# A recommendation tower on one core: one-hot picks regrouped, tile 0 gathered whole, V's gathers moved ahead of tile 1's

## The chip, the core and the metric
The kernel runs on one core of a Trainium2 chip. TensorE (PE) multiplies matrices, VectorE (DVE) and ScalarE (ACT) do elementwise work, GpSimd (POOL) issues the indirect DMAs, SyncE (SP) the plain ones. The metric is the time of one launch in device microseconds. Lower is better.

## The reference, cut to what matters
26 fields are looked up in tables for 1024 rows; two layers of products of fields follow, summed over the embedding, and then a small MLP.
```python
e = jnp.stack([tbl_f[ids[:, f]] for f in range(26)], axis=1)          # (1024, 26, 32)
x1 = jnp.einsum('bik,bjk,hij->bhk', e, e, W1) + b1[None, :, None]     # h = 128
x2 = jnp.einsum('bik,bjk,hij->bhk', x1, e, W2) + b2[None, :, None]
z = jnp.sum(jnp.concatenate([x1, x2], axis=1), axis=-1)               # (1024, 256)
h = jnp.concatenate([z, dense_ctx], axis=1)                           # 16 dense columns
h = jnp.maximum(h @ W_top1 + b_top1, 0.0)                             # 512
h = jnp.maximum(h @ W_top2 + b_top2, 0.0)                             # 256
y = h @ W_top3
```
Six of the tables (fields 4, 6, 13, 14, 24, 25) have 1000 rows, the others 1250 to 125000.

## The kernel before
**Tiles.** The batch is cut into 8 tiles of 128 rows. x2 is never formed: z is linear in the products of three fields, so the kernel multiplies pairs of fields (`prod`, up to 128 rows) with single fields (`mov`) summed over the embedding (`T`), and T with a matrix `V` that W1 and W2 give.

**Start.** PE makes `U` from w1f and w2 in 24 steps (L757 to L767); ACT copies each result to `scratch` (L708 to L715), SP writes it to DRAM (`udram`, 30 DMAs, L336). Eight V steps (L877 to L896) need small["w1a"], to which DVE adds w1b (L486). V is then completed by six indirect DMAs that add rows of udram (`gather_v`, L381), the second three each after its first. DVE multiplies V with factors (L606, v_ready).

**Gathers.** POOL issues one indirect DMA for each field of a tile (`gather_fields`, L365, issued on L368): 20 fields a tile, in three groups. It begins with tile 0 and ten fields of tile 1, waits for udram and the V steps (L397 to L401), then V, six fields, V again, four fields, and from then on tile after tile (L406). `gather_tile` waits for the tile's ids (L375), which SP loads in its loop behind the previous tile's exchange of T rows (`spread`, L341 to L357), and for emb_ready (L377), the last transpose of the tile two before it.

**Picks.** The six small tables aren't gathered. DVE splits them into three bf16 parts (L426 to L434) and makes one-hots: `make_hot` compares the ids of four tiles with `numbers`, one instruction for each of 8 slices (L436). PE multiplies one-hots and parts (L772), DVE adds the parts (`add_parts` L444, `add_later` L454) into prow, and `picked_rows` copies a tile's into its rows (L522). `pick` does tiles 0 to 3 ahead of V's steps, two passes of three fields. `pick_later` does tiles 4 to 7 in three passes of two fields, while PE works on tiles 1 to 3.

**A tile.** DVE: `turn` transposes a group (L509), `products` fills prod (L527). Tiles 0 and 1 go by halves (L588), the rest by groups (L581). ACT: `fill_mov` (L624) and `take_t`, which copies each bank of T out of PSUM (L638); the latter begins for tile 0 only after dense_ready (L730), because `singles` holds the dense inputs that `split_dense` (L466) reads. PE: `make_t` in 16 groups of 4 matmuls over four banks (L800), `make_z` (L822), `make_z1` after the exchange through DRAM (L835), `mlp` (L845), and `top3` inside the next tile's make_t (L869). Tiles 4 to 7 are a loop of two turns on PE (L915).

The order on each engine is written out by hand and by semaphores; there is no planner.

## Time and profile before
| | |
|---|---|
| median of 3 runs | 419.74 us (417.48, 419.74, 436.72) |
| profiled execution | 420.33 us, span 418.5 us |
| busy share of PE, DVE, ACT, POOL | 66%, 40%, 44%, 45% |
| mean granted clock of TensorE | 0.82 |

The profiled execution's own time is 0.6 us above the median. The span is the time from the first to the last instruction on the core; 1.8 us lie around it. The highest run is 4% above the other two.

### The profile page before, as it was taken

To read this page: it belongs to the slowest core of one execution; us is meant where nothing else is said; L and a number is where in the kernel's file an instruction comes from. 1 tells how busy PE (TensorE), PEld (TensorE's weight loads), DVE (VectorE), ACT (ScalarE), POOL (GpSimd) and SP (SyncE) were. 2 spreads that over 40 slices of the span, in tenths; PEclk is the share of its full clock that TensorE was granted. 3 is DMA by queue.
4 is the path that set the end of the run, shared out by engine and by line. 5 is a ranking of instruction groups with operands and counts; after the bars stand their busy time and mean duration, and the time that the engine had idled before them with its cause. 6 is when DMAs were issued, how large, how long until landed. Compare 5 with 4: busy or idle time off the path is not lost.

```text
span 418.5 us, 6461 instructions
## 1 busy us (share of the span) xinstructions
PE 274.4 (66%) x2324; PEld 240.7 (58%) x2324; DVE 166.3 (40%) x610; ACT 182.4 (44%) x555; POOL 186.4 (45%) x170
## 2 busy tenths in 40 slices
PE   3990669667931088841985288733985169888986
PEld 1460539566920078731974188622983169788985
DVE  2999493079400039504590049000570026346000
ACT  5640068344810036501754034412842057694952
POOL 5887618878877602874047600772027700000000
PEclk9997698689965579955798569955899559999999
DMA  8977709750000010000100001000000001001000
GB/s 291 360 189 184 273 2 184 139 98 17 9 14 13 13 24 5 9 13 9 19 12 14 13 2 25 13 14 6 10 20 13 14 2 21 3 0 23 1 16 7
DMA packets 20620, 21.89 MB, mean 52 GB/s; under 512 B 4854, under 2 KB 18828, under 8 KB 19957
## 3 DMA queue, kind: packets, MB, share of 16 engines
q1 hardware_dynamic: 14611, 15.02, 12.2%
q0 software_dynamic: 5984, 6.56, 8.6%
q8 instruction: 14, 0.23, 0.2%
q14 instruction: 9, 0.07, 0.1%
q10 hardware_dynamic: 2, 0.00, 0.0%
HBM read 16.11 MB, written 5.46 MB: 52 GB/s over the span
## 4 chain that ended last, share of the span: by engine, by line
PE 24%; ACT 19%; another core or an unknown queue 17%; issue 15%; DMA 11%; DVE 11%; SPq 1%; ACTq 0%; DVEq 0%
PE tps L815 10%; DMA across<-cross 6%; ACT mov L633 5%; PE mps L772 4%; DMA cross<-T 4%; DVE T L439 3%; ACT singles L663 3%; ACT T L655 3%; ACT T L658 3%; PE tps L855 2%; PE zps L831 2%; ACT T L659 2%; ACT T L656 2%; DMA numbers<-in_numbers 2%
## 5 line engine op out<-in xcount | busy, mean ns | idle before, releaser
L368 POOL DMA_INDIRECT rows<-in_tbl,idx x160 | 176.1, 1100 | 136.4 <-DMA idx<-in_ids 68.9
L815 PE MATMUL tps<-mov,prod 128*121 128x108 f32 (+1 forms) x1024 | 119.1, 276 | 61.1 <-issue 43.0
L815 PEld LDWEIGHTS tps<-mov,prod 128*121 128x121 f32 (+1 forms) x1024 | 111.2, 190 | 70.0 <-issue 49.3
L831 PE MATMUL zps<-T,V 121*128 121x128 f32 (+1 forms) x480 | 56.9, 280 | 7.3 <-issue 7.3
L831 PEld LDWEIGHTS zps<-T,V 121*128 121x128 f32 (+1 forms) x480 | 55.7, 196 | 8.0 <-issue 8.0
L655 ACT COPY T<-tps 121x272 f32<-121x272 f32 x64 | 24.6, 384 | 81.7 <-remote 68.5
L633 ACT COPY mov<-emb 32x256 f32<-32x256 f32 (+1 forms) x128 | 50.4, 394 | 9.3 <-DVE emb L519 8.0
L564 DVE TENSOR_TENSOR prod<-emb 128x208 f32<-128x208 f32 (+2 forms) x48 | 14.4, 299 | 95.4 <-PE tps L815 94.4
L658 ACT COPY T<-tps 64x224 f32<-64x224 f32 x64 | 21.6, 337 | 49.7 <-remote 47.7
L772 PE MATMUL mps<-parts,weights 128*128 128x96 bf16 x128 | 15.1, 256 | 38.2 <-issue 38.2
L541 DVE TENSOR_TENSOR prod<-emb 128x480 f32<-128x480 f32 (+3 forms) x80 | 39.0, 520 | 0.0
L459 DVE TENSOR_REDUCE prow<-mps 128x128 f32<-128x384 f32 x6 | 3.1, 553 | 87.1 <-PE mps L772 68.8
L772 PEld LDWEIGHTS mps<-parts,weights 128*128 128x128 bf16 x128 | 9.9, 123 | 43.1 <-issue 43.1
L549 DVE TENSOR_TENSOR prod<-emb 128x32 f32<-128x32 f32 (+3 forms) x192 | 26.4, 194 | 0.0
L765 PE MATMUL tps<-weights 128*128 128x512 f32 (+3 forms) x48 | 19.5, 570 | 7.2 <-DMA weights<-in_w 7.2
L672 ACT ACTIVATE z<-zps,cin_bk 128x128 f32<-128x128 f32 x16 | 5.8, 367 | 40.3 <-PE zps L831 22.3
L663 ACT COPY singles<-tps 13x208 f32<-13x208 f32 x64 | 20.8, 324 | 0.7
L765 PEld LDWEIGHTS tps<-weights 128*128 128x128 f32 (+1 forms) x48 | 8.7, 198 | 17.8 <-issue 17.8
L656 ACT COPY T<-tps 64x160 f32<-64x160 f32 x64 | 18.2, 284 | 0.0
L855 PE MATMUL tps<-z,top 128*128 128x128 f32 x128 | 15.7, 276 | 1.7 <-ACT z L672 1.7
L719 ACT COPY V<-tps 121x512 f32<-121x512 f32 (+2 forms) x8 | 4.5, 559 | 27.4 <-PE tps L893 26.8
L713 ACT COPY scratch<-tps 128x512 f32<-128x512 f32 (+3 forms) x24 | 11.3, 507 | 11.1 <-PE tps L765 8.6
(75 smaller groups left out, 265.1 us busy)
## 6 DMA issues: line engine op xcount, KB each, us to landing
udram<-scratch SPq DMA_DIRECT2D x22, 169.0 KB
rows<-in_tbl,idx POOLq DMA_INDIRECT x160
weights<-in_w SPq DMA_DIRECT2D x2, 832.0 KB, 8.5
prod<-in_pids SPq DMA_DIRECT2D x1, 1536.0 KB
ids_later<-in_pids SPq DMA_DIRECT2D x1, 1536.0 KB
top<-in_top SPq DMA_DIRECT2D x1, 1028.0 KB
singles<-in_dense SPq DMA_DIRECT2D x1, 770.0 KB
V<-in_picked SPq DMA_DIRECT2D x1, 768.0 KB
```

The lines of the kernel that those rows point to most:

```text
L368: nc.gpsimd.indirect_dma_start(out=rows[par][:, f * K:(f + 1) * K], out_offset=None, in_=tables[FIELDS[f]], in_offset=bass.IndirectOffsetO ...
L541: return nc.vector.tensor_tensor(q[:, :, row:row + np_ * width].rearrange("p u (a b) -> p u a b", b=width)[:, :, :, b0:b0 + nq], e[:, :, p ...
L549: nc.vector.tensor_tensor(q[:, :, row:row + w], e[:, :, p0 + p:p0 + p + 1].to_broadcast([P, U_HALF, w]), e[:, :, p0 + p + 1:p0 + np_], ALU ...
L633: last = nc.scalar.copy(mov[h][g * K:(g + 1) * K, :, g, 1 + f0:1 + f1], emb[par][g * K:(g + 1) * K, h * U_HALF:(h + 1) * U_HALF, f0:f1])
L655: nc.scalar.copy(into(T[par][0:RN[0], 0:T0N, :]), full[0:RN[0], 10:, :, :])
L656: last = nc.scalar.copy(into(T[par][0:LOW, TC1:TC1 + 10, :]), full[0:LOW, 0:10, :, :])
L658: nc.scalar.copy(into(T[par][LOW:P, TC1:TC1 + T1N, :]), full[0:LOW, 4:, :, :])
L663: last = nc.scalar.copy(into(X1), full[LOW:LOW + HALF, 1:1 + HALF, :, :])
L765: nc.tensor.matmul(tps[n % 4][0:r1 - r0, 0:nq * H], w1f[:, g * HALF * F + r0:g * HALF * F + r1], w2[:, first:first + nq * H], start=True, ...
L772: last = nc.tensor.matmul(ps, slots[half][field][:, s, t * P:(t + 1) * P], parts[:, field * SLICES + s, :, :], start=(s == 0), stop=(s == ...
L815: last = nc.tensor.matmul(tps[bk][0:RN[c], v * w:(v + 1) * w], prod[h][:, u, R0[c]:R0[c] + RN[c]], mov[h][:, u, :, M0[c]:M0[c] + MN[c]], s ...
L831: last = nc.tensor.matmul(zps[1][:, 0:P], V[0:rn, v:v + H], T[par][0:rn, c * TC1 + b, :], start=(c == 0 and b == 0), stop=(c == 1 and b == ...
```

## The change
One-hots: `numbers` is copied to a PSUM bank (`cps`), and one tensor_tensor makes all eight slices of a field, with the ids broadcast over the slices and the numbers over the ids. Tile 0's six small fields are gathered like the others, ahead of the rest, so that picks are needed for tiles 1 to 7 only: passes 0 to 2 of two fields for tiles 1 to 4, passes 3 to 5 for tiles 5 to 7. Passes 0 and 1 stand after V's steps and before make_t(0), pass 2 between make_t(0) and make_z(0), passes 3 to 5 with tiles 1 to 3. DVE makes the one-hots of passes 0 and 1 ahead of tile 0, those of pass 2 after it, in `weights`, and `split_dense` follows there. w1a is added before the one-hots. V's gathers follow tile 0's; all fields of tile 1 come behind V's first pass (8) or second (12). In PSUM, z uses zps and wps, h2 one bank (mps) whose two halves are finished one after the other with one signal, and picks use wps and mps. The ids of the later tiles are loaded after the U writes, into `scratch`.
```diff
-TRIPLE = 3
-PASSES = NPICK // TRIPLE
 PAIR = 2
-LATER = NPICK // PAIR
-
-FIRST_V, SECOND_V = 16, 22
-HOT_TILES = TILES // 2
+FIRST, LATER = range(1, 5), range(5, TILES)
+PASSES = 2 * NPICK // PAIR
+
+FIRST_V = NPICK + 8
...
+        HOT = [SLICES * len(tiles) * P // 2 for tiles in (FIRST, LATER)]
+        IDS = [NPICK * len(tiles) * P for tiles in (FIRST, LATER)]
+
+        def hots(x, late, n):
+            at = n * HOT[late]
+            return x[:, at:at + HOT[late]].bitcast(BF16).rearrange("p (s b) -> p s b", s=SLICES)
...
+        slots = [[hots(x, 0, n) for x in (*t_flat, weights) for n in range(PAIR)],
+                 [hots(x, 1, n) for x in (scratch, weights, scratch) for n in range(PAIR)]]
+        late_at = PAIR * HOT[1]
+        ids_hot = [sb("ids_first", [P, IDS[0]], I32)[:], scratch[:, late_at:late_at + IDS[1]].bitcast(I32)]
...
+        zps, wps, mps, cps = (bank(name) for name in ("zps", "wps", "mps", "cps"))
+        pick_banks = (wps, mps)
...
+            for b in range(4):
+                sp.wait_ge(u_written[b], 16 * WRITES[b])
+            sp.dma_start(ids_hot[1], io["pids1"].to_broadcast([P, IDS[1]])).then_inc(ids_loaded[1], 16)
...
+            pool.wait_ge(idx_loaded[0], 16)
+            for f in range(NPICK):
+                nc.gpsimd.indirect_dma_start(
+                    out=rows[0][:, f * K:(f + 1) * K], out_offset=None, in_=tables[FIELDS[f]],
+                    in_offset=bass.IndirectOffsetOnAxis(ap=idx[0][:, f:f + 1], axis=0),
+                ).then_inc(first_gathered, 16)
             gather_tile(0, 0)
             pool.wait_ge(idx_loaded[1], 16)
-            gather_fields(1, range(NPICK, FIRST_V))
...
             gather_v(0)
-            gather_fields(1, range(FIRST_V, SECOND_V))
+            gather_fields(1, range(NPICK, FIRST_V))
             gather_v(1)
-            gather_fields(1, range(SECOND_V, F))
+            gather_fields(1, range(FIRST_V, F))
...
-            def make_hot(half, n):
-
-                for s in range(SLICES):
-                    last = nc.vector.tensor_scalar(
-                        slots[half][n][:, s, :], ids_hot[half][:, n * HALF_B:(n + 1) * HALF_B],
-                        numbers[:, s:s + 1], None, ALU.is_equal)
-                last.then_inc(hot_ready, 1)
...
+            nc.vector.tensor_copy(cps[:, 0:SLICES], numbers[:]).then_inc(table_step, 1)
+            dve.wait_ge(small_loaded, 16)
+            nc.vector.tensor_tensor(small["w1a"], small["w1a"], small["w1b"], ALU.add).then_inc(w1r_ready, 1)
+            dve.wait_ge(table_step, 6)
+
+            def make_hots(i):
+
+
+                late = i >= PASSES // 2
+                n = len(LATER if late else FIRST) * P
+                for f in range(i % 3 * PAIR, (i % 3 + 1) * PAIR):
+                    nc.vector.tensor_tensor(
+                        slots[late][f], ids_hot[late][:, f * n:(f + 1) * n].unsqueeze(1).to_broadcast([P, SLICES, n]),
+                        cps[:, 0:SLICES].unsqueeze(2).to_broadcast([P, SLICES, n]), ALU.is_equal).then_inc(hot_ready, 1)
+
+            def add_parts(i):
+
+                tiles = LATER if i >= PASSES // 2 else FIRST
+                w, at = PAIR * K, i % 3 * PAIR * K
+                dve.wait_ge(pick_full, i + 1)
+                for k in range(2):
+                    t0, t1 = tiles[2 * k], min(tiles[2 * k] + 2, tiles[-1] + 1)
                     last = nc.vector.tensor_reduce(
-                        prow[:, t, m * w:(m + 1) * w].rearrange("b (f k) -> b f k", k=K),
-                        hps[t][:, 0:3 * w].rearrange("b (f s k) -> b f k s", s=3, k=K), mybir.AxisListType.X, ALU.add)
-                    last.then_inc(hot_rows, 1)
-
-            def add_later(m):
-
-                dve.wait_ge(later_full, m + 1)
-                for bk in range(2):
-                    w = PAIR * K
-                    last = nc.vector.tensor_reduce(
-                        prow[:, HOT_TILES + 2 * bk:HOT_TILES + 2 * bk + 2, m * w:(m + 1) * w].rearrange(
-                            "b t (f k) -> b t f k", k=K),
-                        mps[bk][:, 0:2 * 3 * w].rearrange("b (t f s k) -> b t f k s", f=PAIR, s=3, k=K),
+                        prow[:, t0:t1, at:at + w].rearrange("b t (f k) -> b t f k", k=K),
+                        pick_banks[k][:, 0:(t1 - t0) * 3 * w].rearrange("b (t f s k) -> b t f k s", f=PAIR, s=3, k=K),
                         mybir.AxisListType.X, ALU.add)
-                last.then_inc(later_rows, 1)
+                last.then_inc(pick_rows, 1)
...
             dve.wait_ge(ids_loaded[0], 16)
-            for n in range(NPICK):
-                make_hot(0, n)
-
-            dve.wait_ge(small_loaded, 16)
-            nc.vector.tensor_tensor(small["w1a"], small["w1a"], small["w1b"], ALU.add).then_inc(w1r_ready, 1)
+            make_hots(0)
+            make_hots(1)
...
-            split_dense()
-            for m in range(PASSES):
-                add_parts(m)
             for n in range(2):
                 nc.vector.memset(prod[n][:, :, PAD0:SINGLE0], 0.0)
                 last = nc.vector.memset(prod[n][:, :, NS - 1:NS], 1.0)
             last.then_inc(preset, 1)
+            add_parts(0)
...
-                dve.wait_ge(hot_rows, PASSES * HOT_TILES)
-                picked_rows(par, par)
...
+            dve.wait_ge(first_gathered, 16 * NPICK)
+            dve.sem_inc(picked_in[0], 1)
             tile_by_halves(0)
+            add_parts(1)
+
+            dve.wait_ge(pre_free, PRE)
+            make_hots(2)
+            split_dense()
...
+            add_parts(2)
+            dve.wait_ge(pick_rows, 3)
+            picked_rows(1, 1)
             tile_by_halves(1)
 
 
             dve.wait_ge(ids_loaded[1], 16)
-            for m in range(LATER):
-                if m > 0:
-                    tile((m + 1) // 2, (m + 1) % 2)
-                for n in range(m * PAIR, (m + 1) * PAIR):
-                    make_hot(1, n)
-                add_later(m)
-            dve.wait_ge(later_rows, LATER)
+            for i in range(PASSES // 2, PASSES):
+                n = i - PASSES // 2 + 1
+                if n > 1:
+                    tile(n // 2, n % 2)
+                make_hots(i)
+                add_parts(i)
+            dve.wait_ge(pick_rows, PASSES)
...
-            def pick():
-
-                for m in range(PASSES):
-
-                    pe.wait_ge(hot_ready, (m + 1) * TRIPLE)
-                    for t in range(HOT_TILES):
-                        if m:
-                            pe.wait_ge(hot_rows, (m - 1) * HOT_TILES + t + 1)
-                        for f in range(TRIPLE):
-                            last = pick_one(hps[t][:, f * 3 * K:(f + 1) * 3 * K], 0, m * TRIPLE + f, t)
-                        last.then_inc(hot_full[t], 1)
-
-            def pick_later(m):
-
-
-                pe.wait_ge(hot_ready, NPICK + (m + 1) * PAIR)
-                for t in range(HOT_TILES):
+            def pick(i):
+
+
+                late = i >= PASSES // 2
+                pe.wait_ge(hot_ready, (i + 1) * PAIR)
+                if i > 0:
+                    pe.wait_ge(pick_rows, i)
+                for t in range(len(LATER if late else FIRST)):
                     for f in range(PAIR):
-                        at = (t % 2 * PAIR + f) * 3 * K
-                        last = pick_one(mps[t // 2][:, at:at + 3 * K], 1, m * PAIR + f, t)
-                last.then_inc(later_full, 1)
-
-            pick()
+                        field, at = i % 3 * PAIR + f, (t % 2 * PAIR + f) * 3 * K
+                        for s in range(SLICES):
+                            last = nc.tensor.matmul(
+                                pick_banks[t // 2][:, at:at + 3 * K], slots[late][field][:, s, t * P:(t + 1) * P],
+                                parts[:, field * SLICES + s, :, :], start=(s == 0), stop=(s == SLICES - 1))
+                last.then_inc(pick_full, 1)
...
                     if h == 1 and later is not None:
-                        pick_later(later)
+                        pe.wait_ge(h_ready, 7 * before + 7)
+                        pick(later)
...
-                for k in range(4):
-
-                    pe.wait_ge(h_ready, 7 * n + k + 1)
-                    for m in range(2):
+                for m in range(2):
+                    for k in range(4):
+
+                        pe.wait_ge(h_ready, 7 * n + k + 1)
                         w = k * N2 + m * P
-                        last = nc.tensor.matmul(mps[m][:, 0:P], small["top2"][:, w:w + P], h1[:, k, :],
+                        last = nc.tensor.matmul(mps[:, m * P:(m + 1) * P], small["top2"][:, w:w + P], h1[:, k, :],
                                                 start=(k == 0), stop=(k == 3))
-                        if k == 3:
-                            last.then_inc(h_full, 1)
+                last.then_inc(h_full, 1)
...
+            pick(0)
+            pick(1)
             make_t(0)
+            pick(2)
             pe.wait_ge(zw_ready, 2)
             make_z(0, 0)
-
             pe.wait_ge(dense_ready, 1)
             pe.wait_ge(top_loaded, 16)
+            pe.wait_ge(pick_rows, 3)
             mlp(0, 0)
             make_t(1, 0)
-            pick_later(0)
+            pe.wait_ge(h_ready, 7)
+            pick(3)
             make_z(1, 1)
-            pe.wait_ge(later_rows, 1)
+            pe.wait_ge(pick_rows, 4)
             mlp(1, 1)
-            for n in range(2, LATER + 1):
-                make_t(n, n - 1, n - 1)
+            for n in (2, 3):
+                make_t(n, n - 1, n + 2)
                 make_z(n, n % 2)
-                pe.wait_ge(later_rows, n)
+                pe.wait_ge(pick_rows, n + 3)
                 mlp(n, n % 2)
...
```

## Rows read from the trace of the kernel before

**Rows 1.** Windows: us; busy us (instructions) of PE, PEld, DVE, ACT, POOL; PEclk; DMA share; GB/s.
```profile
115.00:149.00 34.00, 6.87 (x37) 4.09 (x38) 0.00 (x0) 2.87 (x10) 22.31 (x24) 0.54 0.07 12
...
149.00:164.00 15.00, 14.68 (x145) 14.47 (x144) 11.12 (x48) 6.58 (x20) 0.00 (x0) 0.90 0.10 18
...
318.00:339.50 21.50, 4.80 (x18) 3.09 (x17) 0.00 (x0) 2.47 (x9) 13.20 (x14) 0.61 0.07 11
...
366.00:392.00 26.00, 23.14 (x228) 22.64 (x229) 11.35 (x54) 19.30 (x63) 0.00 (x0) 1.00 0.05 10
```
**Rows 2.** Timeline of POOL: start us, us, engine, line, operation, out<-in, count [idle before].
```profile
28.98 1.28 POOL L368 DMA_INDIRECT rows<-in_tbl,idx  x1 [0.30 <-issue]
...
60.75 1.89 POOL L387 DMA_INDIRECT V<-udram,vidx  x1 [10.70 <-ACT V L719]
...
97.44 3.34 POOL L368 DMA_INDIRECT rows<-in_tbl,idx  x1 [0.30 <-issue]
...
104.14 5.24 POOL L368 DMA_INDIRECT rows<-in_tbl,idx  x1 [0.30 <-issue]
...
143.38 0.94 POOL L368 DMA_INDIRECT rows<-in_tbl,idx  x1 [0.30 <-issue]
...
168.06 4.84 POOL L368 DMA_INDIRECT rows<-in_tbl,idx  x1 [0.30 <-issue]
...
193.19 0.94 POOL L368 DMA_INDIRECT rows<-in_tbl,idx  x1 [0.30 <-issue]
...
334.30 0.94 POOL L368 DMA_INDIRECT rows<-in_tbl,idx  x1 [0.30 <-issue]
```
**Rows 3.** Timeline of PE.
```profile
26.52 2.20 PE L772 MATMUL zps<-parts,T 128*128 128x96 bf16 x48
...
52.61 2.80 PE L893 MATMUL tps<-weights,small 128*121 128x512 f32 x6
...
87.63 8.39 PE L831 MATMUL zps<-T,V 121*128 121x128 f32 x60 [3.85 <-issue]
...
149.22 3.33 PE L772 MATMUL mps<-parts,weights 128*128 128x96 bf16 x43 [0.46 <-issue]
...
198.09 5.54 PE L815 MATMUL tps<-mov,prod 128*121 128x108 f32 x32 [6.05 <-ACT T L656]
...
339.53 5.72 PE L815 MATMUL tps<-mov,prod 128*121 128x108 f32 x40 [0.38 <-ACT T L656]
```
**Rows 4.** Timeline of DVE.
```profile
15.80 12.75 DVE L439 TENSOR_SCALAR T<-prod,numbers 128x512 bf16<-128x512 int32 x32
...
34.80 0.42 DVE L486 TENSOR_TENSOR small<-small 128x256 f32<-128x256 f32 x1
...
37.68 0.69 DVE L472 CAST h<-singles 128x1024 bf16<-128x1024 f32 x1
...
44.03 0.81 DVE L449 TENSOR_REDUCE prow<-zps 128x96 f32<-128x288 f32 x2
...
53.31 0.25 DVE L524 COPY rows<-prow 128x192 f32<-128x192 f32 x1
...
84.14 2.29 DVE L606 TENSOR_TENSOR V<-V,small 121x2048 f32<-121x2048 f32 x1 [17.88 <-DMA V<-udram,vidx]
...
88.04 2.03 DVE L606 TENSOR_TENSOR V<-V,small 128x1792 f32<-128x1792 f32 x1 [1.61 <-DMA V<-udram,vidx]
...
102.84 6.41 DVE L439 TENSOR_SCALAR weights<-ids_later,numbers 128x512 bf16<-128x512 int32 x16
```
**Rows 5.** Timeline of ACT.
```profile
59.48 0.48 ACT L719 COPY V<-tps 128x384 f32<-128x384 f32 x1 [0.33 <-PE tps L885]
...
66.39 0.39 ACT L655 COPY T<-tps 121x272 f32<-121x272 f32 x1
...
77.21 0.39 ACT L655 COPY T<-tps 121x272 f32<-121x272 f32 x1 [3.43 <-remote]
```
**Rows 6.** Timeline of SP.
```profile
13.30 26.76 SPq L336 DMA_DIRECT2D udram<-scratch  x30
```

More of the change, by code:

```diff
@@ L244, in build @@
         tps = [bank(f"tps{n}") for n in range(4)]
-        zps = [bank(f"zps{n}") for n in range(2)]
-        mps = [bank(f"mps{n}") for n in range(2)]
-        hps = zps + mps
+        zps, wps, mps, cps = (bank(name) for name in ("zps", "wps", "mps", "cps"))
+        pick_banks = (wps, mps)
         udram = nc.dram_tensor("udram", [(UROWS + 1) * F, H], F32, kind="Internal").ap()
@@ L255, in build @@
         hot_ready = sem("hot_ready")
-        hot_full = [sem(f"hot_full{n}") for n in range(HOT_TILES)]
-        hot_rows = sem("hot_rows")
-        later_full = sem("later_full")
-        later_rows = sem("later_rows")
+        pick_full = sem("pick_full")
+        pick_rows = sem("pick_rows")
+        first_gathered = sem("first_gathered")
         idx_loaded = [sem(f"idx_loaded{n}") for n in range(2)]
@@ L671, in take_z @@
                     act.wait_ge(z_full, 2 * n + (k + 1))
-                    nc.scalar.activation(z[:, s, :], zps[s][:, 0:P], ACT.Identity,
+                    nc.scalar.activation(z[:, s, :], (wps, zps)[s][:, 0:P], ACT.Identity,
                                          bias=cin_bk[:, s:s + 1]).then_inc(z_ready, 1)
@@ L681, in take_h2 @@
             def take_h2(n):
+                act.wait_ge(h_full, 6 * n + 5)
                 for s in range(2):
-                    act.wait_ge(h_full, 7 * n + (s + 5))
-                    nc.scalar.activation(h2[:, s, :], mps[s][:, 0:P], ACT.Relu,
+                    nc.scalar.activation(h2[:, s, :], mps[:, s * P:(s + 1) * P], ACT.Relu,
                                          bias=small["b_top2"][:, s:s + 1]).then_inc(h_ready, 1)
             def take_y(n):
-                act.wait_ge(h_full, 7 * n + 7)
-                nc.scalar.copy(y[:, bass.ds(n * P, P)], zps[0][0:1, 0:P]).then_inc(h_ready, 1)
+                act.wait_ge(h_full, 6 * n + 6)
+                nc.scalar.copy(y[:, bass.ds(n * P, P)], wps[0:1, 0:P]).then_inc(h_ready, 1)
             def rest(n, following):
@@ L872, in top3 @@
                     pe.wait_ge(h_ready, 7 * n + k + 5)
-                    last = nc.tensor.matmul(zps[0][0:1, 0:P], small["top3"][:, k:k + 1], h2[:, k, :],
+                    last = nc.tensor.matmul(wps[0:1, 0:P], small["top3"][:, k:k + 1], h2[:, k, :],
                                             start=(k == 0), stop=(k == 1))
@@ L885, in _ @@
                     last = nc.tensor.matmul(tps[bk][LOW:P, 0:nb * H], lhs, w2[:, 14 * H:17 * H], start=True, stop=True)
-                elif c == 0 and b == 12:
-                    nc.tensor.matmul(tps[bk][0:VROWS[0], 0:H], small["w1a"][:, 0:VROWS[0]], w2[:, 25 * H:26 * H],
-                                     start=True, stop=True)
-                    last = nc.tensor.matmul(tps[bk][0:VROWS[0], H:4 * H], small["w1a"][:, 0:VROWS[0]], w2[:, 0:3 * H],
-                                            start=True, stop=True)
                 else:
@@ L973 @@
     arrays["numbers"] = np.arange(P * SLICES, dtype=np.float32).reshape(P, SLICES)
-    arrays["pids"] = a["ids"][:, list(PICKED)].T.reshape(NPICK, 2, -1).transpose(1, 0, 2).reshape(2, -1)
-    for f in FIELDS[NPICK:]:
+    for n, tiles in enumerate((FIRST, LATER)):
+        arrays[f"pids{n}"] = a["ids"][tiles[0] * P:(tiles[-1] + 1) * P, list(PICKED)].T.reshape(1, -1)
+    for f in range(F):
         arrays[f"tbl_{f}"] = a[f"tbl_{f}"]
@@ L984 @@
     out = nc.dram_tensor("out", (B, 1), F32, kind="ExternalOutput").ap()
-    build(nc, aps, [aps.get(f"tbl_{f}") for f in range(F)], out)
+    build(nc, aps, [aps[f"tbl_{f}"] for f in range(F)], out)
     r = run_bass_kernel_spmd(nc, [maps], core_ids=[0])
```

41 lines of the change are left out of this document (10 added, 31 removed).

## The prediction
> **What bounds the kernel now.** I read the windows first, because the busy shares (PE 66%, POOL 45%, DVE 40%) hide the pattern. In two windows like 115 to 149 us and 318 to 339.5 us, PE issues 37 and 18 matmuls while POOL is busy gathering and DVE does nothing; in 149 to 164 us, with POOL silent, PE issues 145 in 15 us; and from 366 us on, when no gather is left, a whole tile takes 26 us [rows 1]. So PE has the work, the operands and mostly no semaphore to wait for ("issue" in the chain), yet goes slowly while POOL issues one gather after the other. The same shows in the chain: each starved stretch ends about 4 us after POOL's last gather of the burst. The bursts end at 144.3, 194.1 and 335.2 us [rows 2]; PE is fast again at 149.2, 198.1 and 339.5 [rows 3]. Two more bursts, not shown, behave alike: five in five. Tiles 1 to 5 therefore take about 48 us, of which the gathers (20 x (0.94 + 0.30) = 25 us) are half, and the end of each burst is what counts.
>
> The exceptions matter. PE ran 60 matmuls without a gap from 87.6 us although POOL was gathering [rows 3]. Around it POOL was held up: 3.34 us for one gather at 97.4, 5.24 us at 104.1 [rows 2]. The last one ends at 109.38, 0.13 us after DVE's sixteen one-hot instructions (102.84 + 6.41 = 109.25) [rows 2, 4]; the 4.84 us at 168.1 is the same event at the next one-hots. During the first one-hots a gather takes 1.28 instead of 0.94 us [rows 2]. My reading: starvation needs several microseconds of undisturbed gathers, and DVE's one-hots disturb them.
>
> **The start, step by step.** Now DVE works from 15.8 to 34.8 us on one-hots, and only then adds w1a, on which the V steps wait [rows 4].
>
> One-hots: the new form is one instruction of 8 x 512 elements, with one operand in PSUM. The two V products give the rate: (2.29 - 2.03) us / 256 elements = 1.0 ns [rows 4]; 4096 elements cost 2.29 + 2048 x 1.04 ns = 4.42 us. Four stand ahead of tile 0: 17.7 us (in the old form four fields took 13 us, all six 19.2). So DVE again reaches about 35 us. If w1a's weights land by about 17 us, w1a is ready then instead of at 35.2; bound above: they were there at 34.8, since DVE did not wait. I take 17, because numbers, issued 2 us earlier, were there at 9.3. The copy to PSUM costs 0.1 us. For the later tiles an instruction has 3072 elements, 3.36 us, 6.7 us a pair against 6.41 us: nothing to win on DVE itself.
>
> V steps: six matmuls of 512 columns take 2.8 us [rows 3]; all steps with their copies ended at 59.96, 7.4 us after they began [rows 3, 5]. They now follow the U steps, 27 to 35 us. U's writes are issued by SP until 40.1 us [rows 6]; with some 3 us to land, that is 43 us. POOL issues 26 gathers first (at 1.24 us each it is done at 40; at 1.58 at 45). V's gathers start at 43.5 instead of 60.75 us [rows 2], 17 us earlier. What hides behind this: top's load and the later ids go through the DMA queues at the same time, and the second V pass waits for the first to land. Three gathers of 2.1 us, eight of 1.25, three of 1.9: V is issued at 65.7, before at 80.
>
> DVE and ACT: tile 0's products need no picks now, but stand behind add_parts(0), thus behind pick(0) on PE (some 64 matmuls; 48 took 2.2 us [rows 3], so 3 to 5 us) at 40 us. By halves a tile costs 12.8 us (from V's product's end at 90.07 to 102.84 [rows 4]). So 54 us. Then come add_parts(1) (1 us), make_hots(2) (8.8 us) and split_dense (37.68 to 44.03, 6.35 us [rows 4]): 70.3 us. ACT's take_t(0) still waits for dense_ready. It began at 66.39 us [rows 5]; now at 70 to 76. This is **the wait that replaces the old one**: 14 us of the start gained on the products are lost again, and tile 0's T is 4 to 10 us later. pick(2) (3 to 5 us) now stands between make_t(0) and make_z(0) on PE, and tile 1's products wait for add_parts(2) behind it.
>
> **What the gathers do then.** POOL has 12 gathers for tile 1 and 40 for tiles 2 and 3 in one row after 65.7 us: 65 us, plus some 5 us of holdups by V's products and tile 1's: 135.5 us against 144.3 us. PE would be free at 139.5. But between the V products (over at 80 us) and tile 1's products nothing on DVE holds POOL up, and the block at the one-hots is gone. PE begins pick(2) at about 82 us. I expect it to be starved from about 86 us, somewhere between pick(2) and make_z(0). Behind it at 139.5 us lie: half of make_z(0) (8.4 us whole [rows 3]) 4, mlp(0) 7.8 (96.0 to 103.8), make_t(1) 11.5, pick(3) 2.5 (48 instead of 64 groups): 165.5. Before, pick_later(0) ended at 149.22 + 3.33 = 152.6 us [rows 3]. That is 12.9 us late. If PE is stopped early enough to stop POOL too (tile 3's gathers wait for tile 1's turn), the sum gives 14 instead.
>
> Then the change gives back: tile 4's burst, 164.5 to 194.1, loses the 4.84 us gather, -4.9 us (4.84 - 0.94 there, and 1.0 on its first two, which took 1.83 and 1.11); two later passes with 16 groups fewer, and PE's code standing otherwise to the bursts (some 90 instructions fewer before the loop, each starved stretch begins that much later in the work), 0 to -10, I take -4. The order of top2 puts three more matmuls behind the last h1, under 0.5 us a tile, mostly hidden by the next make_t. New waits of PE for pick_rows and h_ready are met: DVE's two reductions take 1.0 us.
>
> Sum: 418.5 + 12.9 - 4.9 - 4 = 422.5 span; the profiled execution took 1.8 us more than its span (420.33), which gives **424 us**. The median of the three runs is 419.7.
>
> **Rules against the rows.** The gather at 104.1 us ended 0.13 us behind DVE's one-hots [rows 2, 4]. The Trainium skill, SBUF — State Buffer, section SBUF: two separate sides, says that GpSimd can't write its descriptors while DVE runs in a two-port mode; its section Who interferes with whom says that a DVE instruction with at most one SBUF input outside those modes doesn't contend. By that rule the new one-hots free POOL; the trace agrees with the first half and can't show the second. Slow PE under gathers [rows 1] speaks against the Trainium skill, Runtime: NRT & Kernel Launch, section Instruction fetch mechanics, which says that fetching code is hidden behind the sequencer's own pace. If the slow stretches are code, there would be none by that page, and the time would be that of the first rival.
>
> **Rivals.**
> 1. *PE isn't starved before the end of make_t(1), as now.* For: it ran through 87.6 to 114 us under gathers [rows 3]. Against: those gathers were held up three times. Then all that counts is POOL's end, 139.5 instead of 149.2: -9.7, with -4.9 and -4: 400, so 402 us.
> 2. *Starved only from about 104 us*, where the one-hots used to block POOL. make_t(1) and pick(3) then follow 139.5: 153.5, as before; -4.9 and -4 remain: 411 us.
> 3. *Slower: the free gathers already starve PE, ACT or SP while U is made.* Today gathers come at 1.58 us from 16 to 35 us, because of the one-hots; without that they are undisturbed from 16 to 40. From about 22 us on 17 steps of U and V (68 PE instructions; starved, it does 17 + 18 in 21.5 us, one in 0.6 us [rows 1]) remain; they end at 46 to 48, SP's last 10 writes at 56. V's gathers start at 57, tile 0's products 10 us later than above, dense_ready at 80, POOL's end 149.5: the node at 152.6 comes at 179, +26.5, less 9: 436 span, 438 us. It decides as soon as the U steps on PE end after about 34 us instead of 28.
> 4. *It doesn't do what it says*: an operand in PSUM leaves the gathers at 1.28 us and blocked. V's gathers start at 45.4; PE is protected as now, 4 us are gained, 4.9 are not: about 413 us.
>
> **How the numbers follow.** Forecast 0.36 (417 to 433 by how early PE is stopped), rival 1 0.21, rival 2 0.17, rival 3 0.13, rival 4 0.07, others 0.06. A measurement here tells about 2% from no change, 411.3 to 428.1 us. Faster: rival 1, half of rival 2, parts of the rest: 0.34. Slower: rival 3, the upper end of the forecast, others: 0.26. Same: 0.40. The range holds rival 1's 402 and rival 3's 438: 401 to 438 us.
>
> **What would show it.** V's first gather near 43.5 us and one-hots of 4.4 us; gathers of 0.94 us beside them; ACT's first T copy at 70 to 76 us behind split_dense; few matmuls between 86 and 135 us; POOL's last gather of tile 3 near 135 us, PE fast 4 us later; no gather of 5 us. If PE works through 86 to 115 us, rivals 1 or 2 hold; if U's copies end after 34 us, rival 3. Wrong altogether if PE's slow stretches have nothing to do with POOL.

## The result, and the profile after

| | before | after |
|---|---|---|
| median, 10 runs each on one chip | 430.99 us (417.48 to 438.67) | 438.51 us (435.99 to 441.92) |
| profiled execution | 420.33, span 418.5 | 439.74, span 437.9 |
| mean granted clock of TensorE | 0.82 | 0.80 |

The ratio, taken against the four quickest of the ten runs before (417.5 to 423.1 us), is 1.0435, with a 95% interval of 1.0368 to 1.0503. The change is slower, but by how much is less sure: the medians of all runs are 7.5 us apart (1.7%), the two profiled executions 19.4 us of span, where 4 us more were forecast. The kernel before scatters more than the one after (412.99 to 446.04 us over all its runs here, 435.99 to 441.92 after).

The timeline of VectorE (start us, us, engine, line, operation, out<-in, count, idle before):
```profile
16.95 0.42 DVE L437 TENSOR_TENSOR small<-small 128x256 f32<-128x256 f32 x1 [1.36 <-DMA small<-in_small]
17.29 17.40 DVE L446 TENSOR_TENSOR T<-ids_first,cps 128x4096 bf16<-128x4096 int32 x4
...
38.78 0.10 DVE L495 MEMSET mov<- 32x16 f32 x2 [1.96 <-issue]
40.89 0.10 DVE L495 MEMSET mov<- 32x16 f32 x2 [2.01 <-issue]
...
49.58 0.56 DVE L457 TENSOR_REDUCE prow<-wps 128x128 f32<-128x384 f32 x1 [7.78 <-PE mps L781]
...
63.91 8.74 DVE L446 TENSOR_TENSOR weights<-ids_first,cps 128x4096 bf16<-128x4096 int32 x2
...
122.99 0.56 DVE L457 TENSOR_REDUCE prow<-wps 128x128 f32<-128x384 f32 x1 [39.87 <-PE mps L781]
```
The one-hots cost 17.40 / 4 = 4.35 us (4.42 forecast; the old form is the first row of [rows 4]), and w1a is ready at 17.4. But two clearings of 0.1 us, which wait for no semaphore, come 2 us late. The same on PE and ACT:
```profile
27.30 3.68 PE L874 MATMUL tps<-weights,small 128*128 128x512 f32 x10 [1.65 <-issue]
33.76 1.49 PE L874 MATMUL tps<-weights,small 128*128 128x512 f32 x2 [2.77 <-issue]
38.00 2.08 PE L874 MATMUL tps<-weights,small 128*128 128x512 f32 x2 [2.75 <-issue]
...
44.95 2.74 PE L781 MATMUL wps<-parts,T 128*128 128x96 bf16 x32
...
79.64 11.03 PE L802 MATMUL tps<-mov,prod 128*121 128x108 f32 x88 [16.64 <-ACT T L657]
...
119.52 0.88 PE L781 MATMUL wps<-parts,weights 128*128 128x96 bf16 x9 [0.46 <-issue]
...
163.07 5.17 PE L802 MATMUL tps<-mov,prod 128*121 128x108 f32 x32 [8.28 <-ACT T L657]
...
169.43 0.84 PE L781 MATMUL mps<-parts,scratch 128*128 128x96 bf16 x16
...
212.16 7.38 PE L802 MATMUL tps<-mov,prod 128*121 128x108 f32 x64
...
359.25 4.07 PE L802 MATMUL tps<-mov,prod 128*121 128x108 f32 x21 [9.53 <-ACT T L657]
```
```profile
33.12 0.58 ACT L720 COPY V<-tps 128x512 f32<-128x512 f32 x1 [3.66 <-issue]
...
79.02 0.39 ACT L656 COPY T<-tps 121x272 f32<-121x272 f32 x1 [17.44 <-DVE top1d_part L471]
```
V's steps take from 27.3 to 45.0 us for 7 us of work (e3, below): three engines at once are slow without waiting for anything that the profile names ("issue"). The picks, tile 0's products (50.5 to 63 us) and ACT's first T copy, which answers to the second row of [rows 5], follow from there. GpSimd:
```profile
36.28 0.95 POOL L362 DMA_INDIRECT rows<-in_tbl,idx  x1 [0.30 <-issue]
37.54 0.94 POOL L362 DMA_INDIRECT rows<-in_tbl,idx  x1 [0.30 <-issue]
46.34 1.57 POOL L381 DMA_INDIRECT V<-udram,vidx  x1 [7.86 <-ACT V L720]
...
78.99 3.02 POOL L362 DMA_INDIRECT rows<-in_tbl,idx  x1 [0.30 <-issue]
82.32 1.63 POOL L362 DMA_INDIRECT rows<-in_tbl,idx  x1 [0.31 <-issue]
...
114.21 0.94 POOL L362 DMA_INDIRECT rows<-in_tbl,idx  x1 [0.31 <-issue]
131.30 3.56 POOL L362 DMA_INDIRECT rows<-in_tbl,idx  x1 [16.15 <-DVE emb L512]
...
158.09 0.94 POOL L362 DMA_INDIRECT rows<-in_tbl,idx  x1 [0.30 <-issue]
182.17 0.94 POOL L362 DMA_INDIRECT rows<-in_tbl,idx  x1 [23.13 <-DVE emb L512]
```
V's gathers start 14.4 us earlier than in [rows 2]. Up to 84 us DVE still holds single gathers up: with tile 0's products (3.23 us at 57.7), split_dense (1.74 us at 73.7) and V's products (the 3.02 and 1.63 us above). From there no gather is held until GpSimd has nothing left that it may gather, and 9 us after 84 us PE nearly stands. The stretches, in the columns of [rows 1]:
```profile
93.00:119.50 26.50, 4.75 (x25) 2.08 (x23) 0.00 (x0) 1.43 (x5) 16.97 (x18) 0.55 0.07 12
120.00:145.00 25.00, 22.79 (x223) 21.92 (x221) 20.22 (x61) 13.95 (x44) 11.26 (x9) 0.94 0.09 16
...
190.60:212.00 21.40, 6.34 (x46) 3.57 (x47) 0.00 (x0) 2.87 (x10) 12.71 (x14) 0.60 0.07 12
```
The stream up to 115.15 us stops PE inside pick(2): 25 matmuls in 26.5 us. DVE waits 39.87 us for them, so tile 1's transposes, for which GpSimd waits, come late. GpSimd pauses 16.15 us; in this pause PE is quick (223 matmuls in 25 us). Then tile 3's burst starves it a second time, where the kernel before had one stream up to 144.3.

### The profile page after: what moved, and what is told of

The parts are those of the page before. It is cut to its first block, busy times and chain, and to the rows that moved or that the text cites. A ratio compares the mean times of both kernels' runs of the same rounds, so it can differ in the third digit from the quotient of the medians.

```text
span 437.9 us, 6289 instructions
## 1 busy us (share of the span) xinstructions
PE 274.6 (63%) x2276; PEld 239.5 (55%) x2276; DVE 172.8 (39%) x524; ACT 182.4 (42%) x556; POOL 181.2 (41%) x176
## 4 chain that ended last, share of the span: by engine, by line
PE 27%; another core or an unknown queue 19%; ACT 18%; issue 14%; DMA 11%; DVE 9%; SPq 1%; ACTq 0%; DVEq 0%
PE tps L802 9%; DMA across<-cross 6%; PE tps L766 4%; ACT mov L634 4%; PE wps L781 4%; DMA cross<-T 4%; ACT T L656 3%; ACT singles L664 3%; ACT T L659 2%; PE tps L874 2%; DVE weights L446 2%; PE tps L842 2%; ACT T L657 2%; ACT T L660 2%
## 5 line engine op out<-in xcount | busy, mean ns | idle before, releaser
L362 POOL DMA_INDIRECT rows<-in_tbl,idx x160 | 165.3, 1033 | 160.3 <-DMA idx<-in_ids 72.4
L802 PE MATMUL tps<-mov,prod 128*121 128x108 f32 (+1 forms) x1024 | 119.7, 278 | 94.9 <-ACT T L657 41.7
L802 PEld LDWEIGHTS tps<-mov,prod 128*121 128x121 f32 (+1 forms) x1024 | 112.6, 193 | 103.1 <-ACT T L657 43.4
L818 PE MATMUL zps<-T,V 121*128 121x128 f32 (+1 forms) x480 | 55.7, 277 | 3.7 <-issue 3.7
L818 PEld LDWEIGHTS zps<-T,V 121*128 121x128 f32 (+1 forms) x480 | 54.4, 192 | 4.4 <-issue 4.4
L457 DVE TENSOR_REDUCE prow<-wps 128x128 f32<-128x384 f32 x6 | 3.3, 556 | 125.3 <-PE mps L781 125.3
L557 DVE TENSOR_TENSOR prod<-emb 128x208 f32<-128x208 f32 (+2 forms) x48 | 14.4, 300 | 89.9 <-PE tps L802 59.4
L781 PE MATMUL wps<-parts,weights 128*128 128x96 bf16 x64 | 11.1, 239 | 37.8 <-issue 37.8
L781 PEld LDWEIGHTS wps<-parts,weights 128*128 128x128 bf16 x64 | 5.3, 108 | 43.4 <-issue 43.3
L542 DVE TENSOR_TENSOR prod<-emb 128x32 f32<-128x32 f32 (+3 forms) x192 | 26.5, 196 | 0.0
L657 ACT COPY T<-tps 64x160 f32<-64x160 f32 x64 | 18.2, 285 | 0.0
L446 DVE TENSOR_TENSOR T<-ids_first,cps 128x4096 bf16<-128x4096 int32 x4 | 17.4, 4411 | 0.0
L851 PE MATMUL mps<-h,top 128*128 128x128 f32 x128 | 16.8, 285 | 0.0
L512 DVE STREAM_TRANSPOSE emb<-rows 128x416 f32<-128x416 f32 (+2 forms) x24 | 16.1, 670 | 0.0
L714 ACT COPY scratch<-tps 128x512 f32<-128x512 f32 (+3 forms) x24 | 11.1, 509 | 11.5 <-issue 8.0
```

Of the source, the lines that this page charges most:

```text
L362: nc.gpsimd.indirect_dma_start(out=rows[par][:, f * K:(f + 1) * K], out_offset=None, in_=tables[FIELDS[f]], in_offset=bass.IndirectOffsetO ...
L542: nc.vector.tensor_tensor(q[:, :, row:row + w], e[:, :, p0 + p:p0 + p + 1].to_broadcast([P, U_HALF, w]), e[:, :, p0 + p + 1:p0 + np_], ALU ...
L657: last = nc.scalar.copy(into(T[par][0:LOW, TC1:TC1 + 10, :]), full[0:LOW, 0:10, :, :])
L781: last = nc.tensor.matmul(pick_banks[t // 2][:, at:at + 3 * K], slots[late][field][:, s, t * P:(t + 1) * P], parts[:, field * SLICES + s, ...
L802: last = nc.tensor.matmul(tps[bk][0:RN[c], v * w:(v + 1) * w], prod[h][:, u, R0[c]:R0[c] + RN[c]], mov[h][:, u, :, M0[c]:M0[c] + MN[c]], s ...
L818: last = nc.tensor.matmul(zps[:, 0:P], V[0:rn, v:v + H], T[par][0:rn, c * TC1 + b, :], start=(c == 0 and b == 0), stop=(c == 1 and b == VN ...
```

## The experiments

I call **A** the reading that a dense stream of gathers starves the other engines (slows the issue of their instructions), and that the change lost by laying it over other work. The ratios compare a run with the kernel before on the same chip. Differences between two experiments are often taken across chips, so a few us in them mean little.

**e1: the old one-hots in the new order.**
```diff
-tensor_tensor(slots[late][f], ids.to_broadcast([P, SLICES, n]), cps..., ALU.is_equal)
+for s in range(SLICES):
+    last = tensor_scalar(slots[late][f][:, s, :], ids, numbers[:, s:s + 1], None, ALU.is_equal)
```


> The changed kernel with the one-hots made as before: eight tensor_scalar instructions a field with the numbers in SBUF, at the same places. Theory A (undisturbed gathers starve the engines, and the PSUM form of the one-hots lets the early gathers run undisturbed from 16 to 40 us): the gathers beside the one-hots take 1.28 us instead of 0.94, the V steps on PE finish by about 35 us instead of 44, dense_ready comes 5 to 9 us earlier; the stretch before pick(2) ends is still starved; 430 to 436 us. Rival (the one-hots' form has nothing to do with it; V steps were slow because of something else in the new order): the V steps still end near 44 us and the time stays at 438 us.

Measured: 455.94, 457.12, 457.86 and 430.11 us. The four are too far apart for a ratio. In the trace one gather takes 9.99 us beside the one-hots (held until 30.5), V's steps end at 34.2, and then a stream of gathers without a pause starves both picks up to 115 us. So the form of the one-hots is what made V's steps late (34.2 us here, 45.0 in the changed kernel), as A said; on the time it is inconclusive. e12 repeats it without the starving.

**e2: split_dense ahead of the products.**
```diff
+split_dense()
 for n in range(2):
     nc.vector.memset(prod[n][:, :, PAD0:SINGLE0], 0.0)
...
 make_hots(2)
-split_dense()
```


> The changed kernel with split_dense moved back ahead of the first add_parts, where DVE waits for pick(0) from 42 to 50 us anyway. Theory A (split_dense in front of take_t(0) puts make_t(0) and pick(2) under 32 undisturbed gathers, where PE is starved): take_t(0) begins near 73 us instead of 79, make_t(0) ends 6 us earlier, so pick(2) is done or nearly done when the starving begins; tile 1's turn comes before POOL runs out of gathers, and POOL doesn't pause at 115 us; 418 to 432 us. Rival (the position doesn't matter, pick(2) is caught all the same): a few us at most, 434 to 438 us.

Measured: 417.45 us, ratio 0.9592 (0.9525 to 0.9658), at the lower end of A's range, 21 us less than the changed kernel and 19 less than the kernel before beside it. Its PE timeline:
```profile
57.18 14.69 PE L802 MATMUL tps<-mov,prod 128*121 128x108 f32 x128 [4.77 <-ACT mov L634]
...
71.70 1.52 PE L781 MATMUL wps<-parts,weights 128*128 128x96 bf16 x32
...
103.04 1.10 PE L802 MATMUL tps<-mov,prod 128*121 128x108 f32 x8 [1.34 <-issue]
...
148.71 1.48 PE L781 MATMUL mps<-parts,scratch 128*128 128x96 bf16 x16
```
make_t(0), pick(2), the whole of z and most of make_t(1) get through before 103 us, so GpSimd goes on to tile 3 without its pause and stops at 141.5. pick(3) ends at 150.2 instead of 170.3. The wait for dense_ready is what put pick(2) into the stream.

**e3: waits after every 4th gather.**
```diff
 ).then_inc(gathered[par][group], 16)
+if n % 4 == 3 and f < F - 1:
+    done = 16 * (f - f0 + 1)
+    pool.wait_ge(gathered[par][group], done if it is None else it * (16 * (f1 - f0)) + done)
+    pool.sem_inc(gather_begun, 1)
```


> The changed kernel in which POOL waits, after every fourth gather of tiles 1 to 7, until these have landed. It removes no work and lengthens each burst of 20 gathers by some 5 to 10 us. Theory A (a stream of undisturbed gathers starves PE; short holdups let it go on): PE works through the bursts, tiles 1 to 5 take 30 to 38 us instead of 48, 340 to 400 us. Rival B (PE is starved by any gather in flight, or until a tile's gathers are all in): the bursts only get longer, 450 to 480 us.

Measured: **362.01 us**, ratio 0.8294 (0.8239 to 0.835). The same window as the starved one above, and V's steps:
```profile
93.00:119.50 26.50, 21.11 (x200) 20.37 (x197) 18.88 (x62) 14.13 (x44) 16.48 (x14) 0.87 0.11 18
```
```profile
27.45 6.04 PE L879 MATMUL tps<-weights,small 128*128 128x512 f32 x16 [0.67 <-issue]
33.42 0.54 PE L875 MATMUL tps<-weights,small 128*64 128x384 f32 x1
...
94.16 6.93 PE L823 MATMUL zps<-T,V 121*128 121x128 f32 x60
```
200 matmuls instead of 25 in 26.5 us, beside 14 gathers instead of 18. GpSimd waits 5.1, 3.1, 4.7 and 6.1 us in tile 0, and over 2.1 us each time later. These waits are what the kernel is now bound by. The chain of work that ended last, from its page, by engine:
```profile
POOL 40%; DMA 31%; issue 21%; PE 3%; ACT 3%; POOLq 1%; SPq 0%; DVE 0%
```
GpSimd goes from one tile's gathers straight to the next, DVE waits 72.8 us in all for rows to land, and the end comes 35 us after the last gather (325.7 us).

**e4: 40 more gathers behind the last.** The kernel before; the rows that they bring are read by nobody.
```diff
+pool.wait_ge(half_used[1], TILES - 1)
+for f in range(2 * (F - NPICK)):
+    nc.gpsimd.indirect_dma_start(out=ids_later[:, f * K:(f + 1) * K].bitcast(F32), ...).then_inc(extra_in, 16)
```


> The kernel before with 40 more gathers (they repeat tile 7's into a buffer that nothing reads) that begin when tile 5's make_t is nearly done, at about 349 us, so that they run while PE goes through its loop a second time (tiles 6 and 7), for which the trace showed no further code fetch. Theory C (what starves is the supply of code: PE is slow only when it has to fetch code during gathers): tiles 6 and 7 take 27 us each as before, 420 to 424 us. Rival D (gathers slow PE directly, by memory, semaphores or the weight loads): PE is starved again from about 356 to 402 us, and the time is 440 to 465 us.

Measured: 476.06 us, one run. In windows, and the DMA queues between 359 and 414 us (packets, MB, share):
```profile
387.00:414.00 27.00, 6.87 (x29) 5.88 (x29) 0.00 (x0) 0.00 (x0) 17.86 (x19) 0.50 0.09 12
418.00:445.00 27.00, 24.42 (x200) 24.06 (x201) 11.36 (x54) 18.49 (x61) 0.00 (x0) 0.84 0.05 9
```
```profile
q0 software_dynamic: 1280, 0.66, 8.6%
q1 hardware_dynamic: 338, 0.24, 2.2%
```
The time lies above D's range, and C is out. From make_z(5) to PE's last matmul it takes 359.16 to 472.26, 113.1 us; in the kernel before 349.05 to 416.52, 67.5 us. PE falls behind 7 to 13 us after the first extra gather (359.1) and is free 6 us after the last (410.3). The instruction queues (q8, q14) move nothing in these 55 us, while PE gets 131 matmuls done: what it executes was there already, so code arriving late over these queues isn't the cause. The Trainium skill, Runtime: NRT & Kernel Launch, section Instruction fetch mechanics, says that fetching is hidden; this run doesn't contradict it, and issue is slow all the same.

**e5: the waits of e3 in the kernel before.** The same five lines.

> The kernel before, with GpSimd waiting after every 4th gather of a tile's 20 until those 4 have landed; nothing else differs. Theory A (a long free stream of gathers starves the instruction issue of the other engines, and the change only shifted who pays for it): the kernel before gains as the changed one did, to 362 plus the part that the old order costs without starvation. If the change's own steps (half the work in the one-hots, tile 0's picks gathered from the tables) are worth something once nothing starves, this kernel is 5 to 15 us slower than the paced form of the changed kernel: 367 to 377 us. Theory B (pacing only repaired what the change broke): it stays near 415 to 437 us.

Measured: 386.23 us (379.91 to 388.74), ratio 0.8905 (0.8806 to 0.9005), above the 367 to 377 us expected. So the paced change is some 20 us quicker than the paced kernel before: 24 by the medians, 17.5 by the profiled executions (spans 378.1 and 360.6). Its z of tile 0, which answers to the last row of e3:
```profile
108.60 9.38 PE L836 MATMUL zps<-T,V 121*128 121x128 f32 x60 [28.77 <-DVE V L611]
```
This z is 14 us later, but the 17.5 us don't come from it: this kernel is bound by its gathers too, and its last one ends at 342.7 instead of 325.7 us. 12 of these 17 us are in tiles 2 to 4, whose gathers take 41.7, 38.8 and 38.3 us from first to last instead of 36.9, 36.4 and 33.1; there single gathers beside the one-hots take up to 6.26 us.

**e7: e2 and e3 together.**

> The changed kernel with both earlier edits: waits after every 4th gather, and the split of the dense part ahead of the clearing of the products. If the two gains are of one cause (the split's gain came only from getting ahead of the starved stretch), the time is that of the paced kernel alone, 360 to 363 us. If the split takes VectorE work off the path to tile 0's T whatever the gathers do, it is 5 to 8 us shorter: 354 to 357 us.

Measured: 363.95 us, ratio 0.8364 (0.8276 to 0.8453). e2's 20 us are gone. That fits the first branch, but it can't rule out the second: tile 0's z begins 3.3 us earlier than in e3 (90.83), and where the gathers bind (last one at 329.1 us, end 35 us later) work taken off VectorE's path can't show in the time.

**e8: waits in tile 0's gathers alone.** The edit of e3, for the first call only.

> The changed kernel with the waits only in tile 0's 20 gathers (up to about 40 us), and free streams everywhere later. By my account of the 17.7 us (9 us of them from V's steps on TensorE, starved from 26 to 45 us), V's steps end near 34 instead of 45 us, but the rows of tile 0 land near 56 instead of 41 us, and tile 1 and 2's stream starts later and still starves the picks: 425 to 438 us. If the start were the whole cause, the time would fall under 400 us; if it had no part at all, it would rise above 440 us, since the rows are late.

Measured: 440.39 us, ratio 1.0159 (1.004 to 1.0278). V's steps end at 34.3 us, 11 earlier, and tile 0's make_t goes on at 80.86 instead of 79.64: its rows are late now. pick(2) is starved all the same, from 93 to 126 us (93 to 119.5 in the changed kernel). That is 2 us above the range of my account and inside the branch "no part at all": the delay at the start can't be had back alone.

**e9, e14, e13, e6: a wait after every 10th, 6th, 3rd, 2nd gather.** The edit of e3 with 10, 6, 3 and 2.

> The changed kernel with one wait in the middle of each tile's 20 gathers (after the 10th) instead of four. In the traces so far the other engines fall behind only some 5 to 12 gathers after a stream starts, and recover about 4 us after its last one. If what counts is the number of gathers outstanding at once, 10 are mostly below the onset and a 2 to 3 us wait clears them: 365 to 385 us. If what counts is the mean rate, one wait of 3 us in 25 changes it by a tenth only: 425 to 435 us.

> The changed kernel with a wait for landing after every 6th gather: mean start to start 1.25 us and 2.1 us more every sixth, so 1.6 us a gather (4: 1.8; 10: 1.5). If the mean rate decides and begins to starve at about 1.7, some stretches starve again: 370 to 390 us. If 6 gathers outstanding are still too few to starve anything, GpSimd is done 2 us a tile earlier than with 4: 350 to 362 us.

> The changed kernel with a wait for landing after every 3rd gather. With 4 a tile's 20 gathers take about 33 us, with 2 some 46, and a tile of TensorE's loop takes about 28 us unhindered. GpSimd is then the bound from tile 1 on at both, and what a wait more costs is its 2.1 us: 3 lies between, 380 to 410 us. If starving were still the larger part at 4, 3 would be faster than 362.

> The changed kernel with a wait for landing after every 2nd gather. If the four-gather pacing still leaves the other engines short now and then, this is faster than 362 us: 350 to 360. If the gathers are by then what is late (each wait costs GpSimd some 2.1 us, so a tile's 20 take 46 us instead of 33), tiles 1 to 7 wait for their rows, and it is 385 to 410 us.

| wait after every | none | 10th | 6th | 4th | 3rd | 2nd |
|---|---|---|---|---|---|---|
| tile 5, first to last gather, us | 23.7 | 25.7 | 32.2 | 34.6 | 41.9 | 47.2 |
| time, us | 438.51 | 407.01 | 364.86 | 362.01 | 394.38 | 446.71 |
| last gather's end, us | 355.0 | 330.5 | 296.7 | 325.7 | 356.8 | 407.0 |
| from there to the end of the span, us | 82.9 | 74.8 | 63.5 | 34.9 | 35.5 | 35.1 |

e9's ratio is 0.9315 (0.9174 to 0.9457); for the others the runs of before beside them scatter too much for one. Two forces cross. Towards the left the others starve (in e9 PE does single matmuls between 93 and 103 and between 120 and 149 us, in e14 still for 4 to 6 us at a time, at 134, 157 and 200 us). Towards the right GpSimd is the bound: from every 4th on, the end comes 35 us after its last gather, whatever the pace, and a tile cannot be quicker than its 20 gathers. Every 6th is through with its gathers 29 us before every 4th and ends at the same time, since there PE is behind. Both e9's expectations missed: neither 365 to 385 nor 425 to 435. e13's was met, e14's time lies at the edge of one branch while its trace shows the starving of the other, and e6's was missed by 37 us: it counted 46 us a tile, and its tiles of PE take 40 to 50 us, but the sum over them was put too low.

**e10 and e11: what of the stream starves.** e4 with half the rows, and e4 with gathers farther apart.
```diff
-out=ids_later[:, f * K:(f + 1) * K]... in_offset=...(ap=idx[1][:, g:g + 1], axis=0)
+out=ids_later[0:P // 2, f * K:(f + 1) * K]... in_offset=...(ap=idx[1][0:P // 2, g:g + 1], axis=0)
```
```diff
 ).then_inc(extra_in, 16)
+nc.gpsimd.memset(ids_later[:, 2 * (F - NPICK) * K:4 * (F - NPICK) * K].bitcast(F32), 0.0).then_inc(filled, 1)
+pool.wait_ge(filled, f + 1)
```


> The kernel before with the same 40 extra gathers in the loop's last turn, each of 64 rows instead of 128 (the rest of the kernel unchanged; the extra gathers fill a buffer that nothing reads). If what starves the others is the number of descriptors, TensorE is at most a little behind in that stretch and the end comes 10 to 25 us after that of the kernel before on this chip; if it is the number of gather instructions, it is as with 128 rows: some 40 us later.

> The kernel before with the 40 extra gathers of 128 rows, each followed by a clearing of 1280 numbers a partition on GpSimd, so that gathers start some 2.3 to 3 us apart instead of 1.25, with no wait for any landing. If the rate at which gathers are issued decides, TensorE isn't starved there, and the end comes under 10 us after that of the kernel before; if GpSimd being busy at all decides, or the number of gathers, it is 40 us or more, as with the dense stream.

Measured, one run each: e10 464.4 us, e11 463.5 us. e11's end is its own last gathers' (the last at 453 us), so its time can't be held against the expectation; what counts is PE. First e10's window, then e11's with its GpSimd:
```profile
368.00:407.00 39.00, 6.69 (x24) 4.08 (x23) 0.00 (x0) 2.85 (x8) 24.33 (x27) 0.56 0.05 6
```
```profile
369.00:397.00 28.00, 24.14 (x235) 23.21 (x234) 13.32 (x54) 20.47 (x66) 24.74 (x24) 1.00 0.09 15
```
```profile
370.49 1.18 POOL L418 MEMSET ids_later<- 128x1280 f32 x1
371.94 0.95 POOL L414 DMA_INDIRECT ids_later<-in_tbl,idx  x1 [0.27 <-POOL ids_later L418]
```
With a gather every 2.4 us PE isn't starved at all: make_z(5) to its last matmul takes 355.96 to 424.79, 68.8 us, like the 67.5 of before, though GpSimd is busier than ever. Half the rows at 1.21 us apart starve it like whole ones (350.35 to 460.60, 110.3 us). It is how densely gathers follow one another, not their rows and not GpSimd's being busy. Whether the rate itself decides or the number of gathers not yet landed isn't separated: a longer distance lowers both, and so do the waits of e3.

**e12: e3 with the old one-hots.** The edits of e1 and e3.

> The paced form of the changed kernel (362 us), with the one-hots in their old form: 8 tensor_scalar a field, numbers in SBUF. It prices the PSUM form by itself where nothing is starved. If VectorE's 6.4 us a field against 4.4 lies on the path to tile 0's T (four fields wait there), the time is 368 to 378 us; if the waits for the gathers' landing hide it, 360 to 366 us.

Measured: 374.42 us (373.5 to 377.31), 12.4 us above e3, as the first branch said, but not by its mechanism. My 6.4 us a field was wrong: that is a pair of fields. On DVE the old form is the cheaper one, 12.75 us for four fields against 17.41; it is GpSimd that pays:
```profile
23.80 7.80 POOL L362 DMA_INDIRECT rows<-in_tbl,idx  x1 [5.24 <-DMA rows<-in_tbl,idx]
```
One gather is held for 7.80 us, until just after the one-hots (17.56 to 30.31 us); tile 0's last rows come 6 us later (transposed at 64.05 instead of 57.83), and its z at 99.64 instead of 94.16. More are held beside later one-hots (4.51 us at 124.1), and the last gather ends 12.2 us later than in e3, which is nearly the whole difference. So the new form pays as soon as the others aren't starved, and in the free kernel it is what starves V's steps.

**e15: e3 with V's gathers behind 8 of tile 1's.**
```diff
+gather_fields(1, range(NPICK, FIRST_V))
 pool.wait_ge(vidx_loaded, 16)
...
 gather_v(0)
-gather_fields(1, range(NPICK, FIRST_V))
 gather_v(1)
```


> The paced changed kernel (362 us) with one part of the change undone: tile 1's first 8 gathers ahead of V's, as in the kernel before. If V's rows then end the wait of tile 0's z (94 us there, 109 in the paced kernel before), it is 8 to 14 us slower: 370 to 376 us. If the rest of the 24 us lies in the picks and their PSUM banks, it stays at 360 to 364 us.

Measured: 365.46 us (362.8 to 366.0), 3.5 us above e3, between the two branches. The place of V's gathers is worth little. With e12's 12.4 us that leaves 2 to 8 of the 17.5 to 24 us for the picks, w1a and the banks, which no run separates.

## Why the prediction was wrong

The forecast was 424 us, the range 401 to 438, and the result, 438.5, lies half a microsecond above it, with the sign in the part of the chances that had 0.26. In span, 4.0 us more were forecast and 19.4 measured. Of the 15.4 us between them 4.8 are in the node, the end of pick(3), and 10.6 in what the change was to give back behind it. Step by step:

- *One-hots, w1a, gathers free beside them*: right. 4.35 us, 17 us, and gathers of 0.94 us. Rival 4 fell. The rule of the Trainium skill, SBUF — State Buffer, section Who interferes with whom, that I could not see in the trace of before, is borne out: with one operand in PSUM the gathers stay at 0.94 us, in the old form (e1) they take 1.28 and one 9.99.
- *V steps 27 to 35*: wrong. They took until 45.0, starved by the very gathers that the new form freed. That is the first half of rival 3, which I gave 0.13 because it had to hold for SP and the U steps as well; U ended at 26 us and SP's writes were issued by 41 us (40 before). V's gathers came at 46.3 instead of 43.5, tile 0's products at 50.5 to 63 instead of 40 to 54, ACT's first T copy at 79 instead of 70 to 76. That rival 3 names 438 us, the result, is luck: it had pick(3)'s end at 179 and 9 us given back, measured are 170.3 and nothing given back.
- *PE starved from about 86 to 139.5 in one stretch*: right in kind, at 93, but it was stopped in pick(2) and not in make_z(0), early enough to stop GpSimd, and so there are two starved stretches and not one. My branch for that said 14 us late for pick(3)'s end, my sum 12.9; it is 170.3 against 152.6, **17.7 us**. This term was 4.8 us too small: the start came 9 us late into a sum that had it on time. e8 shows that mending V's steps alone changes nothing, since with slower gathers tile 0's rows are late; e2 shows that what decides is how much PE has behind it when the stream catches it.
- *Tile 4's burst, -4.9*: the gather of 4.84 us is gone, and the burst is 4.5 us shorter (25.1 instead of 29.6). But the time isn't won. PE comes out of the burst with 64 matmuls of make_t(2) before it instead of 32 (the row at 212.16 above, and the one at 198.09 in [rows 3]), so the same piece of work, z of tile 2, begins 16.4 us later than before, and only 1.3 of the 17.7 us are back (before, then after):
```profile
203.48 6.93 PE L831 MATMUL zps<-T,V 121*128 121x128 f32 x60
```
```profile
219.85 6.94 PE L818 MATMUL zps<-T,V 121*128 121x128 f32 x60 [0.32 <-issue]
```
  The traces say why, though no run isolates it: before, PE worked on freely for 11.5 us of that burst (to 176.0), while the one-hots held a gather; now for 8.4 us (to 190.6). By this reading the held gather that I subtracted as a cost had also protected PE.
- *Fewer picks and code position, -4*: wrong in sign. By the same measure, the start of each z, the loss grows from 16.4 us at tile 2 to 18.2, 18.5 and 19.3 us at tiles 3, 4 and 5. GpSimd's own waits before the last three bursts show where:
```profile
229.27 0.94 POOL L362 DMA_INDIRECT rows<-in_tbl,idx  x1 [22.00 <-DMA idx<-in_ids]
...
280.15 0.94 POOL L362 DMA_INDIRECT rows<-in_tbl,idx  x1 [26.22 <-DMA idx<-in_ids]
...
328.97 0.94 POOL L362 DMA_INDIRECT rows<-in_tbl,idx  x1 [24.16 <-DMA idx<-in_ids]
```
  They sum to 72.4 us, in the kernel before 19.23 + 22.58 + 24.10 = 65.9. The bursts are as long as they were; PE comes out of the first ones with more left before it releases the next. In tile 5's too it held out shorter than before (7 instead of 11 us), where the old one-hots had stood beside the gathers; in tiles 6 and 7, which had none, about as long (7 to 9 us).

So the step that failed above all is the give-back: the prediction subtracted 4.9 us for the gather no longer held and 4 for fewer picks and the code's position, while the measured loss grew from 17.7 to 19.4 us. With 17.7 in place of 12.9 and the give-back as forecast, the sum would be 429 us, within the range.

The reading of the bound, that PE is slow because GpSimd gathers, was right, and e3, e4 and e11 show it by adding and removing it. What I did not ask is what follows if it's true: a wait in the stream gives 69 us (431.0 to 362.0), more than any of the orders tried. The order can still be made to pay in a dense stream, as e2's 19 us against the kernel before show. The cause within the chip stays open: not code on the instruction queues (e4), not the number of rows (e10).

## What to carry to other kernels

If an engine "issues" slowly while waiting for nothing, ask who is issuing DMAs without a pause, and slow that down before tuning orders: a wait for landing after every 4th gather cost GpSimd 9 to 13 us a tile and took 17% off the changed kernel's time. Freeing an engine that only has to be in time can slow all others down, and a gain seen in such a state (e2) may be nothing in the paced kernel (e7), whose bound is another. The best pace lies where the two bounds meet, here between every 6th and every 4th; too sparse (every 2nd) is as slow as no pacing. And compare two kernels at the same piece of work, not at the moment when an engine comes free.

## What the hardware showed that I had not expected

- Indirect DMAs issued every 1.25 us starve the instruction issue of PE, DVE and ACT together; at 2.4 us apart nothing is seen (e11), at a mean of 1.7 with a wait after every 6th (e14: 32.2 us for 19 steps) short stretches of it. It sets in 7 to 13 us after the start of an undisturbed stream (e4; 9 in the changed kernel) and ends some 3 to 6 us after its last gather.
- Starved, PE issues about one matmul a microsecond, at gaps near 0.7, 1.4, 2.1 and 2.8 us, and its granted clock is 0.50 to 0.61, the lower of the two levels for most of the stretch; in e11's window it is 1.00.
- Gathers of 64 rows cost GpSimd 0.90 us, of 128 rows 0.94: between these two the price hardly depends on the rows, and neither does the harm.
